# Column-blocked side products behind the value products, and value loads waited for a head at a time

### What is the reference?

```python
xn = _layernorm(x)
q, k, v = (proj(w, b) for each)                       # (4, 16, 2048, 16)
A = S - 128
k_assoc, k_work = k[:, :, :A], k[:, :, A:]            # v the same
idx_scores = relu(einsum('bse,bae->bsa', xn @ wqi.T + bqi, xn[:, :A] @ wki.T + bki))
_, top_idx = top_k(idx_scores, 64)
scores_assoc = einsum('bhsd,bhskd->bhsk', q, gather(k_assoc, top_idx)) * 0.25
scores_work = where(wmask, -inf, einsum('bhsd,bhwd->bhsw', q, k_work) * 0.25)
weights = softmax(concatenate([scores_assoc, scores_work]))
out = weights @ concatenated values                   # gathered ones and window ones
x + (out @ wo.T + bo) + ffn(xn)
```

### Which lines change?

Window products, the turn of the maxima inside the chunks and the output projections are written as matmuls of 32 output rows each, and are issued behind the value products of the step, ahead of the next step's scores. `norm` and `turn` stay as and where they were. The window products and the turn ahead of the first chunk keep the full width. In the second to fourth sequence, GpSimd's queue waits for the loads before only ahead of the first load of each head (4 of a quad's 13 value loads) where it waited ahead of each.

```diff
+GROUP_STARTS = [i for i, load in enumerate(VALUE_LOADS) if i == 0 or VALUE_LOADS[i - 1][0] != load[0]]
...
         for i, (j, to, n, at, first, tiles) in enumerate(VALUE_LOADS):
-            if before is not None:
+            if before is not None and i in GROUP_STARTS:
                 queue.wait_ge(loaded, before + 16 * (len(PAIRS) + i))
...
-    def fill_window(self, pe, count, queries, t, q):
+    def fill_window(self, pe, count, queries, t, q, width=P):
 
         pe.wait_ge(self.misc_drained, count)
         for j in range(4):
-            mm = self.nc.tensor.matmul(self.misc[:, j * WINDOW:(j + 1) * WINDOW],
-                                       queries[0:STACK, 4 * q + j, t * P:(t + 1) * P],
-                                       self.window_keys[0:STACK, 4 * q + j, :], start=True, stop=True)
+            for c in range(0, P, width):
+                mm = self.nc.tensor.matmul(self.misc[c:c + width, j * WINDOW:(j + 1) * WINDOW],
+                                           queries[0:STACK, 4 * q + j, t * P + c:t * P + c + width],
+                                           self.window_keys[0:STACK, 4 * q + j, :], start=True, stop=True)
         mm.then_inc(self.misc_filled, 1)
 
-    def turn_maxima(self, signal):
-        self.nc.tensor.matmul(self.misc[0:TILES * HEADS, 0:P], self.maxima[:, :, :].rearrange("p t h -> p (t h)"),
-                              self.ident[:, :], start=True, stop=True).then_inc(signal, 1)
+    def turn_maxima(self, signal, width=TILES * HEADS):
+        flat = self.maxima[:, :, :].rearrange("p t h -> p (t h)")
+        for c in range(0, TILES * HEADS, width):
+            mm = self.nc.tensor.matmul(self.misc[c:c + width, 0:P], flat[:, c:c + width], self.ident[:, :],
+                                       start=True, stop=True)
+        mm.then_inc(signal, 1)
...
                     for c in range(CC):
-                        mm = nc.tensor.matmul(misc[:, j * DIM:(j + 1) * DIM], normedT[:, c, t * P:(t + 1) * P],
-                                              woT[:, c], start=c == 0, stop=c == CC - 1)
+                        for i in range(0, P, BLOCK):
+                            mm = nc.tensor.matmul(misc[i:i + BLOCK, j * DIM:(j + 1) * DIM],
+                                                  normedT[:, c, t * P + i:t * P + i + BLOCK],
+                                                  woT[:, c], start=c == 0, stop=c == CC - 1)
...
-                        if s in JOBS[n]:
-                            pos, kind, arg = JOBS[n][s]
-                            count = jobs_before(n) + pos
-                            if kind == "window":
-                                ...
-                                select.fill_window(pe, count, queries[1 - u], *arg)
-                            elif kind == "shift":
-                                pe.wait_ge(misc_drained, count)
-                                select.turn_maxima(misc_filled)
-                            elif kind == "norm":
-                                fill_norm(count, n, arg)
-                            elif kind == "turn":
-                                fill_turn(count, arg)
-                            else:
-                                fill_proj(count, arg)
+                        pos, kind, arg = JOBS[n].get(s, (0, None, None))
+                        count = jobs_before(n) + pos
+                        if kind == "norm":
+                            fill_norm(count, n, arg)
+                        elif kind == "turn":
+                            fill_turn(count, arg)
                         if pair_at(n, s):
                             fill_pair(n, *pair_at(n, s))
                         if s > 0:
                             weigh_values(n, s - 1)
+                        if kind == "window":
+                            ...
+                            select.fill_window(pe, count, queries[1 - u], *arg, BLOCK)
+                        elif kind == "shift":
+                            pe.wait_ge(misc_drained, count)
+                            select.turn_maxima(misc_filled, BLOCK)
+                        elif kind == "proj":
+                            fill_proj(count, arg)
```

More of the change, by code:

```diff
@@ L1305, in _ @@
                             exclude(u, n, s, kt)
-                        if s in JOBS[n]:
-                            pos, kind, arg = JOBS[n][s]
-                            count = jobs_before(n) + pos
-                            if kind == "window":
-                                if arg == (0, 0):
-                                    pe.wait_ge(q_loaded[1 - u], 16 * len(PAIRS) * (m + u + 1))
-                                    pe.wait_ge(window_loaded, 16 * len(PAIRS) * ((n + 1) // (CHUNKS // BATCH) + 1))
-                                select.fill_window(pe, count, queries[1 - u], *arg)
-                            elif kind == "shift":
-                                pe.wait_ge(misc_drained, count)
-                                select.turn_maxima(misc_filled)
-                            elif kind == "norm":
-                                fill_norm(count, n, arg)
-                            elif kind == "turn":
-                                fill_turn(count, arg)
-                            else:
-                                fill_proj(count, arg)
+                        pos, kind, arg = JOBS[n].get(s, (0, None, None))
[4 more added lines that the diff above has]
+                            fill_turn(count, arg)
                         if pair_at(n, s):
@@ L1326, in _ @@
                             weigh_values(n, s - 1)
+                        if kind == "window":
+                            if arg == (0, 0):
+                                pe.wait_ge(q_loaded[1 - u], 16 * len(PAIRS) * (m + u + 1))
+                                pe.wait_ge(window_loaded, 16 * len(PAIRS) * ((n + 1) // (CHUNKS // BATCH) + 1))
+                            select.fill_window(pe, count, queries[1 - u], *arg, BLOCK)
[4 more added lines that the diff above has]
+                            fill_proj(count, arg)
                     weigh_values(n, STEPS - 1)
```

### Where does the old version spend its time?

The page is one execution under the profiler, slowest core; times in us unless marked ns, Lnnn a source line. Parts: engine busy times, 40 slices in busy tenths (PEclk is TensorE's granted clock), DMA queues, the critical chain, the costliest instruction groups (busy, mean ns, idle before and its releaser), DMA issues.

```text
span 3111.4 us, 94951 instructions
## 1 busy us (share of the span) xinstructions
PE 2971.6 (96%) x43386; PEld 1112.1 (36%) x43386; DVE 2697.6 (87%) x2541; ACT 2342.0 (75%) x2607; POOL 327.4 (11%) x453
## 2 busy tenths in 40 slices
PE   6889989999999998999999998999999998999998
PEld 3444433333333333333333332333333332333333
DVE  4499967999999999899999997999999998999600
ACT  3555547878787887788888876787878786787886
POOL 3333341000000111000001111000001110000000
PEclk9999999999999999999999999999999999999999
DMA  4667454121113342212022332102123422011100
GB/s 120 150 149 174 145 143 72 24 44 24 38 27 61 57 80 46 43 23 44 23 45 53 66 69 39 40 15 50 28 57 55 83 48 42 20 40 26 22 16 9
DMA packets 284918, 179.91 MB, mean 58 GB/s; under 512 B 179315, under 2 KB 274326, under 8 KB 284502
## 3 DMA queue, kind: packets, MB, share of 16 engines
q1 hardware_dynamic: 268246, 139.97, 20.5%
q0 software_dynamic: 14368, 33.38, 5.6%
q10 hardware_dynamic: 1888, 0.28, 0.1%
HBM read 86.26 MB, written 55.05 MB: 45 GB/s over the span
## 4 chain that ended last, share of the span: by engine, by line
PE 79%; ACT 3%; issue 2%; DVE 0%; DVEq 0%; ACTq 0%
PE outs L1253 30%; PE scores L1299 27%; PE scores L1210 11%; PE scores L1199 4%; ACT probs L1091 3%; PE misc L269 3%; PE misc L1234 2%; PE misc L1220 1%; PE misc L1226 1%; ACT heads_out L1064 0%; PE misc L275 0%; DVE normed L1108 0%; DVE heads_out L1116 0%; DVE y L1123 0%; DVE inverse L1106 0%
## 5 line engine op out<-in xcount | busy, mean ns | idle before, releaser
L1091 ACT ACTIVATE probs<-scores 128x1024 f32<-128x1024 f32 x2048 | 1980.0, 1022 | 518.0 <-PE scores L1210 493.6
L1299 PE MATMUL scores<-queries,keys 99*32 99x512 bf16 x16384 | 1086.8, 381 | 43.4 <-issue 43.3
L340 DVE MAX8 top<-index_scores 128x8 f32<-128x1920 f32 x512 | 1104.5, 2157 | 11.0 <-issue 0.7
L342 DVE MATCH_REPLACE8 index_scores<-top,index_scores 128x1920 f32<-128x1920 f32 x512 | 1097.1, 2143 | 0.0
L1253 PE MATMUL outs<-probs,v_sb 128*17 128x512 f32 x8192 | 1081.3, 600 | 12.0 <-ACT heads_out L1064 6.1
L1299 PEld LDWEIGHTS scores<-queries,keys 99*32 99x32 bf16 x16384 | 469.9, 96 | 898.8 <-issue 654.3
L1210 PE MATMUL scores<-masks,exclude_diag 32*32 32x512 bf16 x15360 | 418.8, 386 | 0.0
L1210 PEld LDWEIGHTS scores<-masks,exclude_diag 32*32 32x32 bf16 x15360 | 132.2, 88 | 411.6 <-issue 411.5
L1253 PEld LDWEIGHTS outs<-probs,v_sb 128*17 128x17 f32 x8192 | 137.2, 95 | 280.2 <-issue 145.1
L281 DVE TENSOR_REDUCE maxima<-misc 128x4 f32<-128x512 f32 x256 | 173.5, 678 | 37.8 <-PE misc L269 37.6
L1106 DVE RECIPROCAL inverse<-misc 128x16 f32<-128x16 f32 x64 | 15.9, 248 | 144.8 <-PE misc L1220 144.8
(11 more groups left out here) (104 smaller groups left out, 1346.7 us busy)
## 6 DMA issues: line engine op xcount, KB each, us to landing
queries<-q_parts SPq DMA_DIRECT2D x96, 256.0 KB, 4.2
keys<-k_parts POOLq DMA_DIRECT2D x84, 256.0 KB, 4.8
q_parts<-parts SPq DMA_DIRECT2D x32, 384.0 KB, 2.8
k_parts<-parts SPq DMA_DIRECT2D x32, 384.0 KB, 2.7
keys<-in_L_attn_x_dram SPq DMA_DIRECT2D x18, 512.0 KB, 3.6
values<-v_out SPq DMA_DIRECT2D x16, 544.0 KB, 5.3
residual<-res SPq DMA_DIRECT2D x16, 512.0 KB, 3.2
y<-residual SPq DMA_DIRECT2D x16, 512.0 KB, 4.5
```

What stands on the lines that cost most here:

```text
L340: self.nc.vector.max(self.top8[:, :], self.index_scores[p][:, :]).then_inc(self.topk_step, 1)
L342: self.nc.vector.match_replace(self.index_scores[p][:, :], self.top8[:, :], self.index_scores[p][:, :], -1.0)\
L1091: nc.scalar.activation(probs[s % 2][:, 2 * h:2 * h + 2], scores[:, buf * 2 * CHUNK:(buf + 1) * 2 * CHUNK] .rearrange("p (a s) -> p a s", a ...
L1299: mm = nc.tensor.matmul(score_bank(turn, j)[c * BLOCK:(c + 1) * BLOCK, :], keys[0:ROWS, head, at:at + BLOCK], queries[u][0:ROWS, head, :], ...
```

### What were the times without the change?

| what | value |
|---|---|
| median of three runs | 3123.05 us |
| profiled execution, its own time | 3113.61 us |
| span of that execution | 3111.4 us |
| mean granted TensorE clock | 0.985 |
| TensorE (PE) busy | 2971.6 us, 96% |
| VectorE (DVE) busy | 2697.6 us, 87% |
| ScalarE (ACT) busy | 2342.0 us, 75% |
| PE idle ahead of scores (L1299), released by "issue" | 43.3 us in 5 waits |
| the three longest "issue" stretches in the chain that ended last | 8.96 us at 1236.13, 14.74 us at 1898.40, 10.93 us at 2565.18 |

### What was predicted before the run?

The prediction took TensorE to bound the attention, with VectorE close behind: 3123 - 40 (stalls) - 20 (window products) - 5 (projections and turns) = 3058 us, plus 5 us back for VectorE, giving 3063 us, between 3040 and 3092 us.

### Did it help?

New time over old: 0.9827, so faster.

The changed kernel takes 3066.03 us (median of four runs, 3058.97 to 3067.52), against 3117.28 us for the kernel before, measured beside it (3109.57 to 3123.28): ratio 0.9827, 95% interval 0.9806 to 0.9848, or 51 us less.

The account below looks back on a forecast made before the run.

Parts of the forecast that it names:

- The stalls: TensorE at the three changes of sequence: missing work of about 40 us in all, all of which should go.
- The mechanism, a chain of loads that was too long by its waits: TensorE waits for GpSimd's load chain; nine of twelve value-load waits per quad go, about 15 us a quad, 60 us over four.
- The window product: On TensorE, each falls from 0.33 to 0.245 us, the time of four 128-column rounds at the scores' pace: 0.085 us less.
- strongest way to a slower kernel: Narrow weight loads not hidden: 0.60 us a window product, 65 us over 240, ending at 3148 us; chance of slower 0.03.
- The gain of this on the whole kernel: Window products save 20 us, projections and turns another 5 us; 5 us given back because VectorE may hold up TensorE.
- starting point: Time of the kernel before from which the forecast subtracted its gains: 3123 us.
- the second term: Narrow side products: 20 us from window products and 5 us from projections and turns, less 5 us for VectorE.

### Why was the prediction right, and one term of it too large?

The main cause of the measured 51 us is the end of three stalls at the changes of sequence, where TensorE waited for the end of a chain of loads: 41 us, and some 8 us came from a faster pace between them. With the value loads waited for once per head and nothing else changed, the kernel fell from 3136 to 3078 us on its chip (ratio 0.9801, 0.9784 to 0.9817); with the narrow side products alone it stayed where it was (ratio 0.9998, 0.998 to 1.0015).

**The stalls, forecast at 40 us: right.** The prediction read them from the instructions that were missing in stretches of 170 us, not from the waits alone. The distances between the once-per-chunk turns of the maxima put them at 41 us (174.1, 178.8 and 176.2 us where a quiet chunk took 162.65 us), against 34.6 us of idle time in the three waits (at the second change 16.2 against 14.7 us). Part of the rest is the clock behind a gap. Busy time by stretch of the kernel before, the 15 us gap, the 4 us behind it and the stretch after:

```profile
1898.00:1913.00 15.00, 0.40 (x4) 0.00 (x0) 9.74 (x7) 0.99 (x2) 3.52 (x7) 0.68 0.08 19
1913.00:1917.00 4.00, 3.86 (x40) 1.00 (x44) 0.00 (x0) 1.33 (x2) 0.00 (x0) 0.51 0.02 4
1917.00:1925.00 8.00, 8.00 (x142) 2.69 (x134) 1.51 (x6) 6.91 (x8) 0.00 (x0) 1.00 0.01 2
```

The third figure from the end is the granted clock: after the gap TensorE ran about 4 us at the lower of its two levels, 1.2 GHz, and did 40 matmuls where the next 8 us hold 142.

**The mechanism, a chain of loads that was too long by its waits: right.** At each change of sequence GpSimd issues 76 loads, and TensorE's last quad of heads waits for the end of them. Nine of a quad's thirteen waits went, which was put at 60 us over four quads; at the second change the chain shrank from 253 to 179 us, 74 us. The idle waits that had to go were only 9 to 15 us per change; the rest is slack.

**The window product, forecast to fall from 0.33 to 0.245 us: right in size, and a little more.** It fell to 0.22 us (median of 217). The 0.245 us was a quarter of the 0.98 us of the scores, and those hold a change of shape too: their four rounds start 0.22 us apart (in the kernel after at 1887.21, 1887.43, 1887.65 and 1887.86 us), and from the last one to the 32x32 mask matmuls (1888.19 us) are 0.33 us. The prediction took the pace of narrow matmuls and named no cause for what full width lost. The narrow weight loads, which the prediction's strongest way to a slower kernel would have left unhidden at 0.60 us a product, are hidden. What went is the cost of changing the width: at full width behind the values the same product cost 0.33 us and made the values ahead of it 0.11 us longer, and narrow it cost 0.22 to 0.23 us in either place. The Trainium skill states in TensorEngine Tiling (Array Packing), Key Properties, that a change of the tiling mode, not just of the tile, drains TensorE; the 0.11 us in and 0.10 us out agree with it.

**The gain of this on the whole kernel, 25 us less 5 us for VectorE: too large.** This is the step that missed. TensorE's own saving was there, and larger than the 25 us: with VectorE's maximum taken over half of its columns (the search then takes 1 us less in every second step) and the narrow jobs put in front of the values, a quiet chunk took 160.4 us instead of 162.65 us, 2.25 us less, or 32 us over fourteen chunks. In the changed kernel it takes 162.05 us: 0.6 us less, 8 us in all. Of the 1.65 us that are missing from each chunk, taken away one after the other, 1.05 us are VectorE's, 15 us in all where 5 were forecast: with the shorter search the same kernel reached 161.0 us, while the same shorter search did nothing for the quiet chunk with full-width side products in front of the values. The other 0.6 us, 8 us in all, go with the place behind the values, which the prediction had at nothing. There TensorE waits 17 times in 900 us for ScalarE's copy of a quad's outputs, and with the jobs in front 5 times; those waits are 4.2 and 2.0 us, some 0.4 us of a chunk, and the last 0.2 us are not assigned. The prediction named VectorE as the taker and gave it 5 us. It compared averages: VectorE was busy 165.19 us of 170 us, a room of 3%, and TensorE's saving is 1.4%. But that room is not spread evenly: in the kernel after, over 900 us, 14.2 us of VectorE's 16 us of waits are waits for projections. In the part of a chunk with window products VectorE has a search operation in each step and, in somewhat more than every second, the maximum of a window product:

```profile
1531.48 2.16 DVE L345 MAX8 top<-index_scores 128x8 f32<-128x1920 f32 x1
1533.56 0.67 DVE L286 TENSOR_REDUCE maxima<-misc 128x4 f32<-128x512 f32 x1
...
1534.22 2.14 DVE L347 MATCH_REPLACE8 index_scores<-top,index_scores 128x1920 f32<-128x1920 f32 x1
1536.40 2.16 DVE L345 MAX8 top<-index_scores 128x8 f32<-128x1920 f32 x1
```

Two such steps, one with a product, take VectorE 4.92 us, and TensorE now 4.65 us (2.44 and 2.21 us) where it was 4.75 us before. So VectorE fell behind there before the change too, and falls behind faster now, until TensorE has to wait for `misc`, the PSUM bank that all side products share. How much of the saving that costs can't be read from this count; the 1.05 us come from the runs. The waits of TensorE in the kernel after, over 900 us, show the two takers; the last two of these lines have no counterpart in the same 900 us before, and the first was 1.6 us in 4 waits there:

```profile
PE outs L1260 <- ACT heads_out L1069: 4.2, 17, 0.4
PE scores L1204 <- ACT probs L1096: 3.0, 16, 0.2
PE misc L271 <- DVE maxima L286: 2.5, 5, 0.5
...
PE misc L1225 <- DVE normed L1113: 1.2, 4, 0.3
```

That the predicted 3063 us is only 3 us from the measured 3066 us is partly luck, as errors cancelled: the starting point was 3123 us and the kernel before came out at 3117 us beside the changed one, and the second term was 12 us too large (20 us net against 8). The forecast gain was 60 us and the measured one 51 us.

Left open: the first turn of the maxima came at 599.2 us instead of 593.8 us. It came at 599.8 us with the loads changed alone and at 595.8 us with the jobs changed alone. The first window product of that chunk was already late by as much (512.6 us instead of 506.8 us; 512.8 and 509.2 us in those two), and neither edit touches the work ahead of it, so this is not put down to the change. Narrow jobs ahead of the values with the full search were not run; whether that order would be faster than the changed kernel is not known.

### What carries over to other kernels?

When a saving on the busiest engine is priced, look for the stretch where the second engine has its work and compare step by step: with an average room of 3% on VectorE, 1.05 us of a saving of 2.25 us (1.4%) on TensorE was lost to it, and 0.6 us more to the place of the jobs. A stall at a rare boundary is best priced by an event that comes once per iteration, as the turn of the maxima here: the distance from one to the next holds the idle time and the slow clock behind it. Where products of different output widths alternate, writing the odd ones in the width of their neighbours saves the change of width, and that can be read from what the instruction ahead of them costs; the place in the order should then be chosen by who waits for what.

### What did the runs show of the hardware?

- Changing from 32-row value products to a full-width product cost TensorE 0.11 us, and changing back 0.10 us (0.98 us against 0.87 us, 0.33 us against 0.22 us). Behind the 32x32 mask matmuls the next product started after 0.36 to 0.37 us whatever its width. Sixteen 96x32 weight loads with 128 columns each took no longer than 0.22 to 0.23 us together.
- The waits on loads differ between sets of runs by more than the rest of the kernel. Kernels with the chained value loads took 3110 to 3147 us over three sets, and their three stalls cost 41 us in one trace and 72.5 us in another (that one with the narrow side products), while a quiet chunk with the old side products was 162.7 us in both sets in which it was traced. How much of this is the chip's was not separated. Such kernels are to be compared beside each other on one chip.
- The value loads let go four at a time were issued 0.52 us apart, and the next wait ended 1.5 to 2.8 us behind the fourth in most groups, about as long as behind most single loads (1.6 to 2.3 us); in two groups of that change of sequence it was 3.6 and 5.0 us, and behind some single loads up to 4.2 us.
